# Moved ranks of some kinds of stages in the list scheduler of a two-layer graph network

## The diff under test

`put` adds a number to the rank of each stage. It is looked up by the first two parts of the stage's name and, failing that, by the kind alone; kinds without an entry keep their rank. A larger rank is later. The tenth of the chain that is subtracted stays as it was, so that 1 in rank stands against 10 us of modelled chain. Ranks of layer one grow by 1 from group to group. `("gather", 0)`, `("weigh", 0)`, `("sums", 0)`, `("turn", 0)` and `("fill", 0)` are stages of layer one; `rows`, `sign`, `norm`, `turn_pens` and `evac` occur in layer one or for its lists; `("back", 1)`, `elu` and `emit` are of layer two. No stage, no operation and no tile is added or removed.

```diff
--- before.py
+++ after.py
@@ -60,6 +60,10 @@
 
 
 V_FIRST = 15
+
+
+LATER = {"rows": 2.0, "sign": 20.0, "norm": 0.5, ("gather", 0): 2.0, ("weigh", 0): -20.0, ("sums", 0): 2.0, ("turn", 0): 1.0, ("fill", 0): 5.0,
+         "turn_pens": 0.5, "evac": 20.0, ("back", 1): 0.5, "elu": 1.0, "emit": 2.0}
 
 
 class Steps:
@@ -190,6 +194,7 @@
 
     def put(self, engine, time, rank, stage, *after, lag=0.15, holds=None, frees=None):
         after = {a for a in after if a}
+        rank += LATER.get(stage[:2], LATER.get(stage[0], 0.0))
         if stage[0] in self.last:
             after.add(self.last[stage[0]])
         self.last[stage[0]] = stage
```

## The program it belongs to

```python
def attention(x1, x2, v, adj):               # per head; x is [2048, 256], adj [2048, 2048] int32
    scores = einsum('hnd,hmd->hnm', q * SCALE, k)
    scores = where(adj > 0, scores, NEG_FILL)
    return einsum('hnm,hmd->hnd', softmax(scores), vv)

def graph_attention(x, adj, W_w, W_b, a):
    h = (x @ W_w.T + W_b).reshape(N, H, D)
    e = leaky_relu(s_src[:, None, :] + s_dst[None, :, :], 0.2)   # s_src = h . a[:D], s_dst = h . a[D:]
    attn = softmax(where(adj[:, :, None] == 0, -1e9, e), axis=1)
    return elu(einsum('ijh,jhd->ihd', attn, h))

x = layernorm(x + attention(x, x2, v, adj))
x = layernorm(x + graph_attention(x, adj, W_w, W_b, a))
```

## Baseline

| | |
|---|---|
| median of 3 runs | 377.36 us (377.27 to 379.22) |
| the profiled execution's own time | 381.03 us |
| its span | 379.3 us |
| TensorE / its weight load busy | 239.0 us (63%) / 166.0 us (44%) |
| VectorE busy | 286.5 us (76%) |
| ScalarE busy | 171.4 us (45%) |
| GpSimd busy | 212.2 us (56%) |
| mean granted TensorE clock | 0.801 |

### Profiler output for the unedited kernel

How to read it: one execution, slowest core, us unless ns; L and a number is a source line. 1 busy time by engine, 2 the same in 40 slices (tenths; PEclk the granted TensorE clock), 3 DMA queues, 4 the chain that set the end, 5 groups by cost and what they waited for, 6 DMA issues and landing times. The chain is left out here.

```text
span 379.3 us, 5122 instructions
## 1 busy us (share of the span) xinstructions
PE 239.0 (63%) x1238; PEld 166.0 (44%) x1238; DVE 286.5 (76%) x834; ACT 171.4 (45%) x466; POOL 212.2 (56%) x327
## 2 busy tenths in 40 slices
PE   0380965663678598778668787683261973497680
PEld 0260733442456366445436554442140742275450
DVE  2976598999999989999997783399323486587882
ACT  5330758845373563567551524320020059156555
POOL 8317666535844786844781711117777777777300
PEclk9996666798598869899998997666565699588796
DMA  8966437986866884622560330003444445545301
GB/s 291 397 178 195 166 143 240 308 292 216 255 228 205 246 281 161 171 90 57 155 180 7 94 108 15 17 30 90 116 107 109 109 124 141 156 109 143 114 2 60
DMA packets 24514, 57.91 MB, mean 153 GB/s; under 512 B 6592, under 2 KB 14912, under 8 KB 22432
## 3 DMA queue, kind: packets, MB, share of 16 engines
q0 software_dynamic: 10032, 31.77, 30.0%
q1 hardware_dynamic: 14448, 25.77, 19.6%
HBM read 53.20 MB, written 4.33 MB: 152 GB/s over the span
## 5 line engine op out<-in xcount | busy, mean ns | idle before, releaser
L1082 POOL DMA_INDIRECT e_ring<-in_kv,e_col_i x78 | 76.3, 978 | 60.1 <-DVE e_col_i L1634 22.7
L1082 POOL DMA_INDIRECT e_ring<-table,e_col_i x78 | 74.9, 960 | 25.1 <-issue 23.9
L1453 PE MATMUL e_po<-e_weighted,e_sel_edges 128*128 128x264 f32 x158 | 49.8, 459 | 12.8 <-DVE e_weighted L1735 11.4
L1175 ACT ACTIVATE e_search<-e_search 128x2048 bf16<-128x2048 int32 x16 | 39.8, 2487 | 15.4 <-DVE e_raw L1531 7.0
L1453 PEld LDWEIGHTS e_po<-e_weighted,e_sel_edges 128*128 128x128 f32 x158 | 33.9, 227 | 23.0 <-DVE e_weighted L1735 14.5
L1531 DVE MAX8 e_raw<-e_search 128x8 f32<-128x512 f32 (+2 forms) x56 | 38.6, 723 | 4.4 <-ACT e_search L1175 3.5
L1400 PE MATMUL e_pq<-e_left,e_sel_rows 128*128 128x256 bf16 x156 | 33.4, 311 | 0.0
L1661 DVE TENSOR_TENSOR e_prod<-e_pq,e_ring 128x512 f32<-128x512 f32 (+1 forms) x40 | 25.5, 672 | 8.3 <-PE e_pq L1400 6.8
L1434 PE MATMUL e_po<-e_mean_row,e_diagonal 128*128 128x264 f32 x64 | 22.9, 442 | 12.7 <-ACT e_diagonal L1198 6.8
L1735 DVE TENSOR_TENSOR e_weighted<-e_ring,e_pc 128x528 f32<-128x528 f32 (+1 forms) x42 | 27.2, 679 | 3.1 <-PE e_pc L1427 1.7
L1453 PE MATMUL e_po<-e_left,e_search 128*128 128x264 f32 x84 | 27.2, 484 | 1.7 <-DVE e_left L1735 1.7
(11 more groups left out here) (228 smaller groups left out, 604.3 us busy)
## 6 DMA issues: line engine op xcount, KB each, us to landing
e_search<-in_adj SPq DMA_DIRECT2D x16, 1024.0 KB, 6.2
table<-e_hx SPq DMA_DIRECT2D x16, 136.0 KB, 3.2
e_ring<-in_kv SPq DMA_DIRECT2D x1, 2112.0 KB, 13.3
out<-e_prod SPq DMA_DIRECT2D x16, 128.0 KB, 2.5
e_ring<-in_kv,e_col_i POOLq DMA_INDIRECT x78, 4.2
e_ring<-table,e_col_i POOLq DMA_INDIRECT x78, 2.9
e_xres<-in_x SPq DMA_DIRECT2D x2, 512.0 KB, 7.6
e_xres<-in_x SPq DMA_DIRECT2D x3, 256.0 KB, 8.3
```

The lines of the kernel that those rows point to most:

```text
L1082: nc.gpsimd.indirect_dma_start(out=rings[layer][:, q % RING[layer], :], out_offset=None, in_=kv if layer == 0 else table, in_offset=bass.I ...
L1175: nc.scalar.activation(val_signs[:, k % 2, :], adj_tile[:, k % 2, :], ACT.Sign, accum_out=signs[:, k:k + 1]).then_inc(s("sgn_ready"), 1)
L1453: last = nc.tensor.matmul(po[n % 2][:, 0:CV], selection(layer, q, 1)[:, 0, :], weighted[plan.weighed_into(b)][:, j * CV:(j + 1) * CV], sta ...
```

## Forecast, written ahead of the run

The prediction took VectorE to bound layer one and the gathers to pace layer two after 256.00. Its terms, 6 + 2 - 2 = 6 us off 377.4, gave 371.4 us; it predicted 371.5 us, range 363 to 384.

## Measured

New time over old: 0.974, so faster.

The changed kernel takes 371.51 us (median of 5 runs, 366.73 to 372.69), the kernel before 377.57 us (median of 5, 377.27 to 380.56). The ratio is 0.974, with a 95% interval of 0.969 to 0.980; it is formed without the disturbed runs, and the quotient of the medians of all runs is 0.984. The profiled execution has a span of 369.9 us against 379.3 us, 9.4 us less.

What follows compares the result with a forecast made beforehand.

Steps and rivals of the forecast that it cites:

- The gathers of layer two set the pace behind that point: Layer two: from the first gather at 256.00 the gathers set the pace for 123.3 us, so little is gained there.
- Six of the 10.78 us come back because the copies of the last edge matrices come earlier: End of layer one: VectorE's 10.78 us idle for TensorE's sums shrinks by about 6 us through earlier ScalarE edge copies.
- The new ranks of `sign` and `evac` bring these copies forward: ScalarE, end of layer one: projection evacuation and sign stage rank far behind the last edge copies; reason for the 6 us.
- Two us gained by filling VectorE's waits and two given back by later sums: VectorE: scoring fills the 6.1 us wait for moved queries, worth 2 us; later sums and norms cost about 2 at the tail.
- term for the tail: End of layer one, between last weighing and first gather: about 6 us of VectorE's 10.78 us wait for sums comes back.
- The slower side: Later search delays lists and gathers, VectorE waits again, layer two's gathers start about 264: 385 us; slower by over 0.5%, chance 0.28.

## Review

### Why the prediction was right, and where it was off

**The main cause.** The changed kernel is faster because VectorE's wait of 10.78 us for the last sums of layer one shrinks to 1.76 us, and with it the stretch from the last weighing to the first gather of layer two, 24.4 us before and 15.1 and 15.3 us in two traces of the changed kernel. That is 9.1 to 9.3 us of a span that fell by 9.4 us in the first trace and 11.0 us in the second. Order has the larger share, and the clock a part. With the end of layer one alone reordered in the kernel before (the last group's edge transposes early, its sums ahead of the projection of tile 13) the kernel took 0.984 of before, and the wait fell to 4.8 us. With that end alone put back in the changed kernel it took 0.987 of before, and the wait was 6.85 us, 5.1 us longer than in the changed kernel. By the starts and durations of the same matmuls the 9.0 us of the wait are about 5.1 us for the order of this end, 2.6 us for projections and sums that ran at a higher granted clock, and 1.3 us for the projection of tile 12, which begins that much earlier against the weighing. That the rest of the new order is what raises the clock isn't shown.

**The gathers of layer two set the pace behind that point: right.** The prediction took the 123.3 us from the first gather to the end as given. In the two traces of the changed kernel it is 122.7 and 122.2 us, and 121.7 to 124.1 us in the five other kernels. GpSimd's 78 gathers with the idle time between them take 100.0 us of it before and 100.6 us after. They take 0.96 and 0.97 us each on average; the 1.17 us that the prediction gives for each is the first one's alone, and its sum doesn't use it.

**Six of the 10.78 us come back because the copies of the last edge matrices come earlier: right in kind, too small.** These copies, on ScalarE, moved from 237.66 and 242.45 to 216.98 and 228.33, and 9.0 us came back. The term was mis-sized because it counted only the copies. Moving the transposes and copies alone in the kernel before gave 2.4 us at the first gather (ratio 0.994), as the sums then still stood behind two projections. With the sums also ahead of one of these projections the first gather came a further 3.3 us earlier (250.27 against 253.60). And the clock was left out: the prediction took the 10.78 us as work in a wrong order, though part of it was work at 1.2 GHz. Eight matmuls of 3.86 us beside eight equal ones of 1.94 us show that in two rows. Of this clock, the Trainium skill says in "TensorE: Matmul & The Clock Gate", Part 1, that it has two states, 1.2 GHz and 2.4 GHz; the traces here agree, with 2.23 us at a granted clock of 0.50 and 1.21 us at 1.00 for the same four matmuls of a projection. The same page says in Part 2 that matmuls stay in program order. The trace of the kernel in which only the transposes and copies moved agrees: the edge copies were done at 228.74 and the weighing at 232.25, and the sums began at 238.02, behind the projection of another tile.

**The new ranks of `sign` and `evac` bring these copies forward: wrong as the reason.** With these two ranks alone the kernel took 0.985 of before, so they help. But the edge copies stayed behind both projections, at 230.96 and 233.87; what differs in the trace is that the projections began 4.8 us earlier and ran at the full clock. The four ranks of search, gather, weighing and sums, without sign and evac, took 0.979 of before and cut the wait to 1.43 us. The rank of the sums offers a reason, which no run tested alone. Sums wait for the edge transposes of their own chunks, so the pair that can turn round is above all the sums of the group before and the transposes of the last group: in rank, chains left aside, these sums stood 1.6 ahead (4.9 against 6.5) and stand 0.4 behind with the 2.0 added. The trace of the changed kernel fits, with the larger copy of the last edge matrices at 216.98 and eight matmuls of the earlier group's sums at 220.63. But the order is not the sums' rank alone: worked out from the code, without a run, the scheduler's list puts the last group's first transposes ahead of both projections with this one rank, and also with the other twelve without it. Which of the thirteen ranks is needed, one by one, wasn't run.

**Two us gained by filling VectorE's waits and two given back by later sums: the net was about right, the two terms were not.** The wait for the moved queries fell by 5.4 us (6.8 to 1.4), and the wait for gathered keys rose by 6.1 us (0.8 to 6.9). The last weighing ended at 231.57 before and at 232.04 and 230.72 after. What was given back was not at the tail, where the prediction put it, but mostly early in layer one: 5.6 of the 6.9 us are three waits that end by 66.6. That the later ranks of gathers and search cause them wasn't tested.

**The total.** That the prediction's 371.5 us meets the measured 371.51 us is luck: its terms were further off than that. By the medians the gain is 6.1 us; by the ratio (0.974, 0.969 to 0.980) it is about 9.7 us, and the sum gave 6 us. Its term for the tail was too small by 3 us, and its other terms came to zero.

**The slower side: it didn't happen.** It needed the later search to make lists and gathers late, and so a second wait of about 10 us for VectorE. The longest wait for gathered keys in the changed kernel was 2.1 us.

**What stays open.** How much the order ahead of the last weighing gains. Three traces with the old order there show the last weighing's end at 231.57, 231.71 and 232.25, two of the changed kernel at 232.04 and 230.72, so about half a microsecond. With the changed kernel whose end was put back, which has the new order up to there, it ended at 228.29; counted in, that makes 1.5 us, and executions of this order differed by up to 3.8 us at the last scan. And why the clock stays full from 232 to 236 in all five traces with a new order ahead, and falls to 0.50 to 0.57 in all three with the old one: TensorE was busy for 5.55 to 5.63 of the 8 us up to 232 in these three and for 5.22 to 6.83 us in the five, which doesn't tell them apart. No run isolated the clock.

### What to carry to other kernels

At a boundary where everything behind hangs on the last tile, read each engine's own order in the last stretch: what stands between the last input and the instruction that waits for it, and does any of it belong to the path. Here two projections stood there, one of which could come later, and transposes of matrices that could be turned 10 us earlier. Before a wait is priced as order, compare the durations of equal matmuls in it with those elsewhere: of the 10.8 us here, 2.6 to 3.5 us were clock. And a rank that delays one kind of stage is also a rank that lets another go first; look for the pair it turns round.

### What was not expected of the hardware

The granted clock of a stretch went with the order of work well ahead of it. From 232 to 236 it was 0.50, 0.57 and 0.53 in the three traces with the old order ahead of 226, and 1.00 in the five with other orders. Whether the order sets it is open, as the clock also differs between executions of one order: from 212 to 215 it was 1.00 in the kernel before and 0.50 in the one whose end alone was reordered, though their orders are the same up to there. Equal programs also don't run equally: in two traces of the same kernel the last weighing ended at 232.04 and 230.72. And one order can spread more than another: the scan of the third group from the end begins at 193.64, 193.62 and 193.75 in the three traces with the old order, and at 189.30, 188.14 and 185.59 in the three with the changed kernel's order.
